# Turned values of a gated delta rule: moved from their banks by ScalarE, placed around the news of chunks one and two

### What does this kernel compute?

```python
mixed = silu(causal_conv4(hidden @ W_qkv))        # over time, per channel
q, k, v = split(mixed)                            # q, k are l2-normalised
vb, kb = v * beta, k * beta
attn = inverse_of_unit_triangular(kb @ k.T * decay)   # per chunk
for each chunk j:
    v_new = attn @ vb[j] - (attn @ (kb[j] * exp(g))) @ state
    out_j = exp(g) * (q[j] @ state) + (q[j] @ k[j].T * decay) @ v_new
    state = state * exp(g_last) + (k[j] * exp(g_last - g)).T @ v_new
y = rmsnorm(out * silu(z)) * norm_w @ W_out
```

### What was edited?

`move_v` leaves VectorE's program and is added to ScalarE's, as an activation Copy with the same scale column. Its place changes too: moves 0 and 2 stand ahead of `scale_news` in chunks one and two, moves 1 and 3 right behind it. ScalarE waits for the `root` column and for the last use of the old values before move 0.

```diff
@@ -1398,6 +1398,15 @@
                         ins.then_inc(decayed, 1)
                     act.activation(t.Un[:, c % 2, :], pair(banks[3]), ACT.Copy).then_inc(news_moved, 1)
 
+                def move_v(m):
+
+                    act.wait_ge(spare_ready, at[f"vt{m}"] + 1)
+                    for i in range(2):
+                        c = 2 * m + i
+                        ins = act.activation(V(o)[:, c, :], spare(f"vt{m}")[:, i * R * P:(i + 1) * R * P], ACT.Copy,
+                                             scale=t.root[:, c:c + 1])
+                    ins.then_inc(given(f"vt{m}"), 1)
+
                 def move_k(i):
 
                     act.wait_ge(spare_ready, at[f"kt{i}"] + 1)
@@ -1440,8 +1449,15 @@
                         if follow:
                             act.wait_ge(spare_ready, at["nq"] + 1)
                         move_yT("pyt0", 0)
+                    if follow and c == 1:
+                        since(act, rest_ready, z["rest_ready"])
+                        since(act, roots, z["roots"])
+                    if follow and c in (1, 2):
+                        move_v(2 * c - 2)
                     if scan:
                         scale_news(c)
+                    if follow and c in (1, 2):
+                        move_v(2 * c - 1)
                     if past and c == 3:
                         move_yT("pyt1", 1)
                     if follow and c == 1:
@@ -1560,15 +1576,6 @@
                     dve.wait_ge(y_summed, z["y_summed"] + n)
                     dve.tensor_scalar(var, t.ss[:, :], 1.0 / P, 1e-6, ALU.mult, ALU.add).then_inc(var_ready, 1)
 
-                def move_v(m):
-
-                    dve.wait_ge(spare_ready, at[f"vt{m}"] + 1)
-                    for i in range(2):
-                        c = 2 * m + i
-                        ins = dve.tensor_scalar(V(o)[:, c, :], spare(f"vt{m}")[:, i * R * P:(i + 1) * R * P],
-                                                t.root[:, c:c + 1], None, ALU.mult)
-                    ins.then_inc(given(f"vt{m}"), 1)
-
                 def add(name, i, at_col):
 
                     dve.wait_ge(spare_ready, at[name] + 1)
@@ -1639,11 +1646,7 @@
                                       ).then_inc(blocks_in, 1)
                     if conv and c == 2:
                         tap(0, 3)
-                    if follow and c == 1:
-                        since(dve, roots, z["roots"])
-                        move_v(0)
                     if follow and c == 2:
-                        move_v(2)
                         dve.wait_ge(grams, z["grams"] + 2)
                         weigh(0, 0, PT(o)).then_inc(PT_ready, 1)
                     if follow and c == 3:
@@ -1682,8 +1685,6 @@
                         tap(c // 2, 1 if c < 5 else 2)
                     if scan and c < NC - 1:
                         next_state(c)
-                    if follow and c in (1, 2):
-                        move_v(1 if c == 1 else 3)
                     if scan:
                         gate_y(c)
                     if conv and c in (1, 3):
```

### What did one profiled run look like?

The page is one execution under the profiler, slowest core; times in us unless marked ns, Lnnn a source line. Parts: engine busy times, 40 slices in busy tenths (PEclk is TensorE's granted clock), DMA queues, the critical chain, the costliest instruction groups (busy, mean ns, idle before and its releaser), DMA issues. The chain is left out here.

```text
span 3079.0 us, 51602 instructions
## 1 busy us (share of the span) xinstructions
PE 2656.9 (86%) x18582; PEld 1854.0 (60%) x18590; DVE 1964.5 (64%) x3979; ACT 1364.2 (44%) x2571; POOL 1518.4 (49%) x3383
## 2 busy tenths in 40 slices
PE   5677856369999999999999999999999999997597
PEld 2444344247767677676777777777676777676242
DVE  5355454256777777777777777777777777763413
ACT  5233132235545555555455555554555555443111
POOL 0111022065666666656666666666666656663000
PEclk9678978579999999999999999999999999999799
DMA  1011000111111111111111111111112111110000
GB/s 50 24 36 36 0 29 13 38 35 49 46 39 45 39 51 58 59 46 39 46 39 49 52 53 59 39 46 39 49 35 68 49 51 46 39 46 8 28 0 28
DMA packets 113748, 123.03 MB, mean 40 GB/s; under 512 B 75744, under 2 KB 93024, under 8 KB 104800
## 3 DMA queue, kind: packets, MB, share of 16 engines
q1 hardware_dynamic: 113504, 119.83, 12.5%
HBM read 101.20 MB, written 2.88 MB: 34 GB/s over the span
## 5 line engine op out<-in xcount | busy, mean ns | idle before, releaser
L1131 PE MATMUL psum<-x,d_w 128*128 128x512 f32 x1024 | 501.4, 614 | 52.6 <-DVE d_cv L1539 24.9
L1084 POOL TENSOR_TENSOR d_inv<-d_inv,d_prod 128x126 f32<-128x126 f32 (+22 forms) x992 | 364.4, 367 | 77.7
L1080 POOL TENSOR_TENSOR d_prod<-d_inv,d_blk 128x126 f32<-128x126 f32 (+22 forms) x992 | 349.4, 352 | 77.5 <-DVE d_blk L1637 2.3
L1396 ACT ACTIVATE d_Und<-psum,d_sc 128x128 f32<-128x128 f32 x448 | 139.8, 364 | 478.4 <-PE psum L1181 478.4
L1131 PEld LDWEIGHTS psum<-x,d_w 128*128 128x128 f32 x1024 | 187.5, 196 | 208.9 <-issue 153.4
L1140 PE MATMUL psum<-d_wz,x 128*128 128x256 f32 x1024 | 271.2, 387 | 3.7 <-DVE d_V L1568 0.2
L1539 DVE SCALAR_TENSOR_TENSOR d_cv<-psum,d_taps,d_cv 128x1023 f32<-128x1023 f32 (+2 forms) x192 | 243.5, 1268 | 20.3 <-ACT d_cv L1410 19.0
L1583 DVE SCALAR_TENSOR_TENSOR d_rest<-psum,d_mine,d_V 128x128 f32<-128x128 f32 x448 | 135.8, 345 | 174.6 <-PE psum L1240 174.4
L1171 PE MATMUL psum<-d_yq,d_wo 128*128 128x512 f32 x520 | 244.4, 603 | 0.8 <-ACT d_yq L1382 0.8
L1595 DVE SCALAR_TENSOR_TENSOR d_S<-d_S,d_mine,psum 128x128 f32<-128x128 f32 x384 | 115.4, 342 | 177.3 <-PE psum L1195 177.3
L1388 ACT ACTIVATE d_z<-psum 128x256 f32<-128x256 f32 x256 | 98.2, 383 | 267.9 <-PE psum L1140 267.9
(11 more groups left out here) (299 smaller groups left out, 5986.5 us busy)
## 6 DMA issues: line engine op xcount, KB each, us to landing
d_G<-rows SPq DMA_DIRECT2D x32, 1024.0 KB, 5.4
d_qe<-rows SPq DMA_DIRECT2D x32, 1024.0 KB, 4.7
d_w<-in_w_heads SPq DMA_DIRECT2D x17, 512.0 KB, 3.3
d_inv<-seed SPq DMA_DIRECT2D x32, 256.0 KB, 2.6
d_TT<-d_TTc SPq DMA_DIRECT2D x128, 64.0 KB, 2.3
m_bx<-m_xbc SPq DMA_DIRECT2D x16, 256.0 KB, 2.7
d_wz<-in_w_gates SPq DMA_DIRECT2D x16, 256.0 KB, 3.0
d_wo<-in_w_out SPq DMA_DIRECT2D x16, 256.0 KB, 2.6
```

The lines of the kernel that those rows point to most:

```text
L1080: pool.tensor_tensor(prod, T[:, 0:m, j:j + 1].to_broadcast([P, m, w]), mid(A[:, j, j + 1:], m), ALU.mult).then_inc(solve_step, 1)
L1084: pool.tensor_tensor(T[:, 0:m, j + 1:], T[:, 0:m, j + 1:], prod, ALU.add).then_inc(solve_step, 1)
L1131: mm = pe.matmul(wide[:, j * W:(j + 1) * W], t.w[:, kt, w * P:(w + 1) * P], x[:, kt, b * L + j * W:b * L + (j + 1) * W], start=kt == 0, st ...
L1396: ins = act.activation(t.Und[:, c % 2, r * P:(r + 1) * P], banks[3][:, r * P:(r + 1) * P], ACT.Copy, scale=sc(b)[:, 2, c, r:r + 1])
```

### What were the times without the change?

| | |
|---|---|
| median of 3 runs | 3081.18 us (3080.58 to 3081.77) |
| the profiled execution, its own time | 3080.78 us |
| its span in the profile | 3079.0 us |
| TensorE matmul busy | 2656.9 us (86%) |
| VectorE busy | 1964.5 us (64%) |
| ScalarE busy | 1364.2 us (44%) |
| GpSimd busy | 1518.4 us (49%) |
| granted TensorE clock, mean of the span | 0.941 |
| granted TensorE clock, 1583 to 1651 us (part of a steady step) | 1.00 |

### What did the forecast say?

TensorE was taken to set the pace, idle only for the turned values' banks: 1.45 - 0.1 = 1.35 us a step, times 32 = 43 us, with 1 to 2 us allowed for GpSimd's solve; predicted 3040 us, range 3028 to 3062 us.

### Faster or slower?

Faster: a run takes 1.5% less time than it did.

| | before | after |
|---|---|---|
| median of 5 runs each | 3080.58 us (3079.00 to 3081.77) | 3033.22 us (3031.50 to 3034.06) |
| span of the profiled execution | 3079.0 us | 3032.3 us |
| VectorE busy | 1964.5 us | 1867.6 us |
| ScalarE busy | 1364.2 us | 1463.2 us |
| GpSimd busy | 1518.4 us | 1518.5 us |

The changed kernel takes 0.9847 of the time of before, with a 95% interval of 0.9833 to 0.9860: 47.4 us less.

The account below looks back on a forecast made before the run.

Parts of the forecast that it names:

- The bound: Steady steps: TensorE sets the pace, nearly never idle except waiting for banks of the turned values, about 1.43 us a step.
- the second: Turn of values in the step shown, said to stand until 1597.64 with TensorE idle 1.45 us, awaiting VectorE's value move.
- VectorE gets to the tap about 1.5 us sooner, and both releases come early together: VectorE, without four chunk-one moves ahead of the third key tap, reaches it about 1.5 us sooner; TensorE is released earlier.
- Its 3.8 us of VectorE for all moves of a step: VectorE: taking eight moves a step away, at 0.476 us each, was to save it 3.8 us.
- ScalarE has room: ScalarE: a 128x256 pair takes 0.8 us; the first fills a gap, the others stand where ScalarE waited for TensorE anyway.
- The first pair of moves holds up the scaled copy of the chunk's news by 0.1 us: ScalarE, between the key chain's start and the scaled news: the first pair delays the news by about 0.1 us.
- The sum: 1.45 - 0.1 = 1.35 us a step, times 32: Whole kernel: TensorE's 1.45 us wait less 0.1 us news delay, over 32 steps, gains 43 us.
- GpSimd's solve may be the next bound, but costs next to nothing yet: GpSimd's solve, read by VectorE: slack of 1.84 us exceeds 1.35 us, so at most 1 to 2 us lost overall.
- The strongest way to the other side: ScalarE, chunks one and two: late turned values make pairs delay the state chain 0.8 us each, 51 us total, about 3089 us.

### Why was the prediction right, and which term was mis-sized?

The change took 47.4 us off (3080.58 to 3033.22 us); forecast were 3040 us and a gain of about 41 us.

**The main cause.** In every steady step TensorE must start the next convolution product in chunk two, and from there to the next step's block transpose the time is fixed (59.40 us before, 59.39 us after). Two chains led to that product, and before the change both ended at nearly the same moment. One was VectorE's program, which runs without a gap from the block transpose to the end of its third tap of the key convolution (a multiply-add that reads the PSUM banks which the product overwrites) and had two pairs of moves in it. It ended 8.62 us after the start of the transpose. The other was the bank of the second turned values: VectorE freed it only behind the state update, TensorE's next turn of values waited for it until 5.48 us, and from there TensorE had no further wait until the product, at 8.67 us. The change shortened both, and the product starts 7.12 us after the block transpose; over 30 steady steps that makes 46.6 of the 47.4 us. That both had to be shortened was shown one by one. With the bank freed early but all moves still on VectorE the kernel took 3079.31 us, no gain. With the moves on ScalarE and dummy work of the same form left on VectorE in chunk one it took 3080.98 us, no gain either. With VectorE relieved but the bank freed late it took 3059.24 us, 20 us of 47; that bank was still free 0.55 us sooner than before, and the product came 0.62 us sooner. And with only the chunk-one moves given to ScalarE it took 3032.88 us, the whole gain.

**The bound.** The forecast said that TensorE sets the pace and that its only real idle time was the wait for the banks, 1.43 us a step. Right in the main: that wait of 47.3 us is down to 0.7 us. (In the rest of the step, from the product to the next transpose, its matmuls also left 1.39 us idle, the same before and after.) The turn that the forecast calls the second is `turn_v(2)`, the third of the step; it waits for the bank of the second. But the wait was only the first place where TensorE met VectorE's lateness. When the bank alone came early, the same idle time turned up a little later in the same step, 0.92 us of it ahead of the product of the keys with the state. A wait's size and its releaser told how much time there was, not that freeing this one bank would give it back.

**VectorE gets to the tap about 1.5 us sooner, and both releases come early together.** Right, and this was the step that mattered: the tap ends 1.56 us sooner. The forecast showed no working for its 1.5 us. The two pairs had taken 0.83 + 0.86 = 1.69 us of VectorE in the step shown, and other operations of the stretch became a little longer. (Its 3.8 us of VectorE for all moves of a step was too much: pairs run back to back in 0.83 to 0.86 us, and VectorE is busy 97 / 32 = 3.0 us less a step. The sum did not use it.)

**ScalarE has room.** Right. A pair of 128x256 moves was estimated at 0.8 us and took 0.83 us.

**The first pair of moves holds up the scaled copy of the chunk's news by 0.1 us.** This term of the sum was mis-sized. The copy starts 0.95 us after the block transpose in both kernels (1593.11 - 1592.16 and 1573.55 - 1572.60), so it measured 0.00 us. The pair took 0.83 us, longer than the gap of 0.71 us, but it started at 1572.73, 0.11 us before the row of the operation ahead of it ends (1571.72 + 1.12), and was done at 1573.56.

**The sum: 1.45 - 0.1 = 1.35 us a step, times 32.** It measured about 1.55 us a step over 30 steady steps. So the gain of a step was put too low and the number of steps slightly too high, and the two errors partly cancel. Beside the 0.1 us above, the sum had left out a second wait of the same stretch: the product of the gates in chunk one waited for the first bank, with 0.32 us of idle time in the step and 9.6 us in 31 places by the trace of before, and that is gone too. Against it stand two new waits of 0.16 us for VectorE. By the idle times of TensorE's matmuls and weight loads: 1.45 + 0.32 - 0.16 - 0.16 = 1.45 us, and the step's own length says 1.55 us; the last 0.1 us is within what such modelled ends can tell.

That the wait for the bank was a good price is in part luck. The turn itself starts 2.01 us sooner (3.47 instead of 5.48 us), but the product now waits for the tap, so the gain has the size by which VectorE's chain became shorter (1.56 us), and the old wait of 1.45 us happened to be about as long.

**GpSimd's solve may be the next bound, but costs next to nothing yet.** Right, and closer than it reads: the time from the end of the solve to VectorE's read of it fell from 1.84 us to 0.29 us. The forecast set 1 to 2 us aside for it; no loss of this kind is seen in the steady steps, where the stretch from the product to the next transpose did not grow (59.56 us in one of the 30, 59.41 us or less in the others).

**The strongest way to the other side,** news held up by full pairs because turned values come late, did not happen: in chunk two the pair of moves stood well ahead of the copy of the news (1576.71 to 1577.55, the copy at 1579.34).

The Trainium skill, in Perfetto Trace Analysis, Optimizing Scalar/DVE Operations, says that moving work to ScalarE may make sense if VectorE is saturated. By its mean of 64% of the span VectorE was not, yet the move paid; in the 8.67 us that counted it was busy for 8.67 us. This case agrees with the page only if saturation is read over the stretch that sets the step.

### What carries over to other kernels?

Before a wait is priced at its length, look at what the releasing engine does after it: if that engine is busy without a gap up to the next thing that the waiting engine needs, a reordering that leaves the same work ahead of that thing does not pay; taking work off it did. (Whether it would pay to put other work of VectorE behind the third tap was not tried.) Cut both traces at a fixed event and at the next meeting point of the engines; the two lengths say at once where a gain lies and where it doesn't. And when two chains end together, test each alone: here the early bank alone gave 0 us, the relieved VectorE with a bank 0.55 us sooner gave 20 us, and both together 47 us.

### What did the runs show of the hardware that was not expected?

In this case VectorE operations with two operands in SBUF ran badly beside GpSimd. The rows are from a kernel in which ScalarE makes the moves and VectorE runs, in their four old places, dummy pairs of scalar_tensor_tensor, 128x320, with both operands in SBUF. A pair took 0.99 us in chunk one, and 1.81 us where GpSimd's 128x1024 product (1.90 us, 1619.16 to 1621.06) was running when it started; it ended 0.81 us after GpSimd did. GpSimd pays too: an operation of 128x8 that takes 0.20 us elsewhere took 0.58 us beside the first pair.

```profile
1616.33 0.20 POOL L1038 TENSOR_TENSOR d_spare<-d_rstd 128x8 f32<-128x8 f32 x1
...
1617.46 0.99 DVE L1583 SCALAR_TENSOR_TENSOR d_dump<-x,d_nw 128x320 f32<-128x320 f32 x2
1617.46 0.58 POOL L1038 TENSOR_TENSOR d_spare<-d_rstd 128x8 f32<-128x8 f32 x1
```

The Trainium skill, in SBUF — State Buffer, SBUF: two separate sides, says that VectorE and GpSimd share a pair of ports as an exclusive lock, that a VectorE operation with two SBUF inputs takes it too against a GpSimd operation that reads SBUF, and that the one that comes second is blocked until the first has ended. The rows of 1.81 and 0.58 us agree with that; they show durations, not the lock itself. The old moves read PSUM, and dummy operations that read PSUM as they do, run in the two old places of chunk one, kept to 429 to 529 ns (median 478); the second of their pairs in the step shown took 0.92 us beside the same GpSimd product.
